# Attention scores on two half-height tiles in three passes instead of one full-height tile in four

### What does this kernel compute?

```python
x = x + xattn(layernorm(x), ctx, ctx, mask)      # x (4, 2048, 512), ctx (4, 154, 512), 16 heads of 32
#   q, k, v = per-head projections; attn = q @ k.T / sqrt(32), masked; p = softmax(attn)
#   out = (p @ v, heads side by side) @ Wo.T
x = x + ffn(layernorm(x))                        # 512 -> 2048 -> 512, each: x @ W + b + gated experts
```

### Which lines change?

q stays as it leaves PSUM: all 128 rows (four heads) of its high part in one slot of `qT`, of its low part in the other, one ScalarE copy and one VectorE subtraction for a group. The keys of four heads stand once, heads 0 and 1 in rows 0 to 63, heads 2 and 3 in rows 64 to 127, each pair block-diagonal over 2 x 154 columns. `score` makes three passes, and in each two matmuls over 64 rows, one for each pair of heads and PSUM bank. Group 0's keys take 4 copies and 4 subtractions in place of 8 each, the other groups 4 DMAs each; the GpSimd copies are gone. VectorE takes the first q ahead of the first row statistics. The diff, without the declarations and the narrower memsets:

```diff
@@ -154,7 +154,6 @@
     17: [("stats", 1, 3)],
 }
 POOL = {
-    0: [("key1",)],
     1: [("wv", 0), ("wv", 1)],
     2: [("wv", 2)],
     3: [("wv", 3)],
@@ -277,7 +276,8 @@
         wq = mem.place("wq", [P, G, 2, C, P], F32R)
         wq_raw = mem.over(wq_at, "wq_raw", [P, G, 2, C, P], F32)
         mem.place("w2_0_end", [P, 4 * (DZ - D)], F32)
-        keys = mem.place("keys", [P, G, 2, 2, PAIR], F32R)
+        keys = mem.place("keys", [P, G, 2, PAIR], F32R)
+        mem.place("sums_end", [P, G * 2 * PAIR], F32)
         pT_at = mem.at
         pT = mem.place("pT", [P, 2, 2, HG, TILE], F32R)
         left_at = mem.at
@@ -478,10 +477,8 @@
 
 
             for h in range(HG):
-                for half in range(2):
-                    first = half * HALF + h % 2 * DK
-                    yield (keys[first:first + DK, g, h // 2, :, h % 2 * KEYS:(h % 2 + 1) * KEYS],
-                           slice(h * DK, (h + 1) * DK))
+                rows = slice(h * DK, (h + 1) * DK)
+                yield keys[rows, g, :, h % 2 * KEYS:(h % 2 + 1) * KEYS], rows
 
         with nc.Block() as block:
 
@@ -505,9 +502,8 @@
                 for g in range(1, G):
                     sp.wait_ge(keys_zeroed, 1 if g < G // 2 else 2)
                     sp.wait_ge(lo["K"], g + 1)
-                    for nth, (place, rows) in enumerate(key_blocks(g)):
-                        if g > 1 or nth >= HG:
-                            sp.dma_start(raw(place), raw(k_parts[rows, g % 2, :, :])).then_inc(keys_placed[g], 16)
+                    for place, rows in key_blocks(g):
+                        sp.dma_start(raw(place), raw(k_parts[rows, g % 2, :, :])).then_inc(keys_placed[g], 16)
                     if g == 1:
                         sp.dma_start(mask_in[:, 1, :, :], mask_rows[1]).then_inc(loaded["mask1"], 16)
                         sp.dma_start(b_raw[:, :], Bb).then_inc(loaded["b"], 16)
@@ -564,19 +560,21 @@
                     if s == 0 and t == 0:
                         if g > 0:
                             pe.wait_ge(keys_placed[g], placed(g))
-                        if g == 1:
-                            pe.wait_ge(keys_pooled, HG)
-                    for p in range(2):
-                        if u == 0:
-                            pe.wait_ge(*((lo["K"], 1) if p else (key0_lo, 1)))
-                        if s == 0:
-                            pe.wait_ge(lo["Q"], 2 * number(("Q", t, g)) - 1 + p)
-                        if u > 0:
-                            pe.wait_ge(scores_read, pair(u - 1, p))
-                        for j in (HI, LO):
-                            last = pe.matmul(score_bank[p][:, 0:PAIR], qT[:, g % 2, p, s * P:(s + 1) * P],
-                                             keys[:, g, p, j, :], start=(j == HI), stop=(j == LO))
-                        last.then_inc(scores_full, 1)
+                    for nth, (i, j) in enumerate(PARTS):
+                        if s == 0 and nth == 0:
+                            pe.wait_ge(hi["Q"], number(("Q", t, g)))
+                        if u == 0 and nth < 2:
+                            pe.wait_ge(lo["K"] if j == LO else key0_hi, 1 if j == LO else HG)
+                        if s == 0 and i == LO:
+                            pe.wait_ge(lo["Q"], number(("Q", t, g)))
+                        for p in range(2):
+                            if u > 0 and nth == 0:
+                                pe.wait_ge(scores_read, pair(u - 1, p))
+                            own = slice(p * HALF, (p + 1) * HALF)
+                            last = pe.matmul(score_bank[p][:, 0:PAIR], qT[own, g % 2, i, s * P:(s + 1) * P],
+                                             keys[own, g, j, :], start=(nth == 0), stop=(nth == len(PARTS) - 1))
+                            if nth == len(PARTS) - 1:
+                                last.then_inc(scores_full, 1)
 
                 def transpose_probs(u):
                     s, group = u % SUB, u // SUB
@@ -671,8 +669,7 @@
 
 
                         signal = y1_copied if before[:2] == ("Y", 0) else freed[before[0]]
-                        pe.wait_ge(signal, MEANS[before[1]].stop if before[0] == "M" else
-                                   number(before) * (2 if before[0] == "Q" else 1))
+                        pe.wait_ge(signal, MEANS[before[1]].stop if before[0] == "M" else number(before))
 
 
                 def turn_x(t, s, place, a=None):
@@ -1095,12 +1092,10 @@
 
                             if g >= 3:
                                 act.wait_ge(keys_placed[g - 2], placed(g - 2))
-                                act.wait_ge(keys_pooled, HG)
                             last = copy(k_parts[:, g % 2, HI, :], psum[:, 0:KEYS])
                     elif a[0] == "Q":
                         g = a[2]
-                        copy(qT[0:HALF, g % 2, 0, :], psum[0:HALF, :]).then_inc(hi["Q"], 1)
-                        last = copy(qT[HALF:P, g % 2, 1, :], psum[HALF:P, :])
+                        last = copy(qT[:, g % 2, HI, :], psum[:, :])
                     elif a[0] == "V":
                         if a[1] == 0:
                             act.wait_ge(zeros, 2)
@@ -1458,22 +1453,18 @@
                     psum, n = bank_of(key), number(key)
 
                     if a != ("K", 0):
-                        dve.wait_ge(hi[a[0]], 2 * n - 1 if a[0] == "Q" else n - 1 if a[0] == "K" else n)
+                        dve.wait_ge(hi[a[0]], n - 1 if a[0] == "K" else n)
                     if a[0] == "K":
                         if a[1] == 0:
                             for nth, (place, rows) in enumerate(key_blocks(0)):
-                                dve.wait_ge(key0_hi, nth // 2 * 2 + 2)
+                                dve.wait_ge(key0_hi, nth + 1)
                                 last = less(place[:, LO, :], psum[rows, 0:KEYS], place[:, HI, :])
-                                if nth == HG - 1:
-                                    last.then_inc(key0_lo, 1)
                         else:
                             own = k_parts[:, a[1] % 2, :, :]
                             last = less(own[:, LO, :], psum[:, 0:KEYS], own[:, HI, :])
                     elif a[0] == "Q":
                         g = a[2]
-                        less(qT[HALF:P, g % 2, 0, :], psum[0:HALF, :], qT[0:HALF, g % 2, 0, :]).then_inc(lo["Q"], 1)
-                        dve.wait_ge(hi["Q"], 2 * n)
-                        last = less(qT[0:HALF, g % 2, 1, :], psum[HALF:P, :], qT[HALF:P, g % 2, 1, :])
+                        last = less(qT[:, g % 2, LO, :], psum[:, :], qT[:, g % 2, HI, :])
                     elif a[0] == "V":
                         for h in range(HG):
                             cols = psum[:, :].rearrange("p (g h k) -> p g h k", g=G, h=HG)[:, :, h, :]
@@ -1694,8 +1685,8 @@
                 for c in range(C):
                     prepare(("xT", 0, c))
                 take(("K", 0))
+                take(("Q", 0, 0, WHOLE))
                 prepare(("stats", 0, 0))
-                take(("Q", 0, 0, WHOLE))
                 prepare(("mask", 0))
                 for u in range(ALL_UNITS):
                     read_scores(u)
@@ -1874,15 +1865,6 @@
                         pool.wait_ge(whi["lora"], 1)
                         nc.gpsimd.tensor_tensor(ar[:, :, Q:Q + AR], ar_raw[:, :, :], raw(ar[:, :, 0:AR]),
                                                 ALU.subtract).then_inc(wlo["lora"], 1)
-                    elif what == "key1":
-
-                        pool.wait_ge(probs_normed, u + 1)
-                        pool.wait_ge(keys_zeroed, 1)
-                        pool.wait_ge(lo["K"], 2)
-                        for nth, (place, rows) in enumerate(key_blocks(1)):
-                            if nth < HG:
-                                nc.gpsimd.tensor_copy(place, raw(k_parts[rows, 1, :, :])).then_inc(keys_pooled, 1)
-                                pool.wait_ge(keys_pooled, nth + 1)
                     elif what == "y":
 
                         s = a[1]
```

More of the change, by code:

```diff
@@ L409, in build @@
         keys_placed = [sem(f"keys_placed{g}") for g in range(G)]
-        keys_pooled = sem("keys_pooled")
-        key0_hi, key0_lo = sem("key0_hi"), sem("key0_lo")
+        key0_hi = sem("key0_hi")
         zeros = sem("zeros")
@@ L455, in placed @@
         def placed(g):
-            return (HG if g == 1 else 2 * HG) * 16
+            return HG * 16
         def y_place(p, t, s):
@@ L1686, in add_y @@
                     nc.vector.tensor_tensor(rows, psum, rows, ALU.add).then_inc(y2_added, 1)
-                nc.vector.memset(raw(keys[:, 0:G // 2, :, :, :]), 0.0).then_inc(keys_zeroed, 1)
+                nc.vector.memset(raw(keys[:, 0:G // 2, :, :]), 0.0).then_inc(keys_zeroed, 1)
                 prepare(("centre", 0))
@@ L1920, in _ @@
                 nc.gpsimd.memset(normed[:, :, :], 0.0).then_inc(zeros, 1)
-                nc.gpsimd.memset(raw(keys[:, G // 2:G, :, :, :]), 0.0).then_inc(keys_zeroed, 1)
```

(1 more changed line is left out.)

### What did one profiled run look like?

How to read it: one execution, slowest core, us unless ns; L and a number is a source line. 1 busy time by engine, 2 the same in 40 slices (tenths; PEclk the granted TensorE clock), 3 DMA queues, 4 the chain that set the end, 5 groups by cost and what they waited for, 6 DMA issues and landing times.

```text
span 355.5 us, 5982 instructions; the slowest of 8 cores (352.4 to 355.5 us)
## 1 busy us (share of the span) xinstructions
PE 338.2 (95%) x1931; PEld 292.8 (82%) x1931; DVE 266.2 (75%) x713; ACT 183.2 (52%) x509; POOL 128.4 (36%) x160
## 2 busy tenths in 40 slices
PE   5869999999999999999999999999999999999996
PEld 5758887778888777878668999899898998999874
DVE  3978789998979995468878669396585775856746
ACT  2847999999987898256734032222331333221120
POOL 9147977777764666046500400300302003000000
PEclk9889999999999999999999999999999999999999
DMA  6992707300003012106001000304004021020006
GB/s 147 256 281 68 167 14 242 114 2 0 3 1 123 1 42 78 59 1 185 2 0 29 32 2 4 119 0 124 0 2 121 2 78 44 2 64 2 0 2 236
DMA packets 14703, 23.56 MB, mean 66 GB/s; under 512 B 3568, under 2 KB 5872, under 8 KB 14192
## 3 DMA queue, kind: packets, MB, share of 16 engines
q1 hardware_dynamic: 14672, 23.17, 21.9%
HBM read 20.28 MB, written 2.10 MB: 63 GB/s over the span
## 4 chain that ended last, share of the span: by engine, by line
PE 74%; DVE 11%; DMA 4%; ACT 4%; POOL 3%; issue 2%; SPq 2%; DVEq 0%; POOLq 0%; ACTq 0%
PE banks L897 23%; PE banks L735 22%; PE banks L664 15%; DVE probs L1508 4%; DMA wk_raw<-Wk 4%; PE banks L892 3%; PE banks L577 2%; PE banks L757 2%; PE banks L587 2%; DVE pT L1338 2%; ACT probs L1127 1%; PE banks L707 1%; SPq L494 1%; DVE xrow L1686 1%; POOL wk L1845 1%
## 5 line engine op out<-in xcount | busy, mean ns | idle before, releaser
L897 PEld LDWEIGHTS banks<-w2s,hid 128*128 128x128 f32 x576 | 76.4, 189 | 2.6
L897 PE MATMUL banks<-w2s,hid 128*128 128x270 f32 x576 | 77.7, 289 | 0.0
L1228 ACT ACTIVATE hid<-hid_raw 128x512 fp32r<-128x512 f32 x32 | 20.2, 633 | 93.9 <-DVE hid_raw L1568 93.9
L1952 POOL TENSOR_TENSOR w_raw<-w_raw 128x256 f32<-128x256 f32 x28 | 24.2, 865 | 116.0 <-DMA w_raw<-Wf 114.3
L1686 DVE TENSOR_TENSOR xrow<-banks,xrow 128x540 f32<-128x540 f32 (+1 forms) x64 | 45.0, 709 | 19.1 <-PE banks L897 18.4
L1127 ACT ACTIVATE probs<-probs,neg_top 128x154 f32<-128x154 f32 x128 | 52.5, 418 | 3.1 <-DVE neg_top L1508 3.0
L735 PE MATMUL banks<-xops,w1s 128*128 128x512 f32 x210 | 53.0, 393 | 0.0
L735 PEld LDWEIGHTS banks<-xops,w1s 128*128 128x128 f32 x210 | 38.3, 188 | 7.7 <-DVE hid_raw L1568 0.5
L1508 DVE CUSTOM_DVE_ANT_0 probs<-banks,bias,rstd 128x154 f32<-128x154 f32 x128 | 40.6, 373 | 4.4 <-PE banks L577 2.9
L1906 POOL TENSOR_TENSOR normed<-probs,inv_total 128x512 f32<-128x512 f32 x32 | 33.4, 1043 | 21.9 <-DVE inv_total L1517 21.7
L577 PE MATMUL banks<-keys,qT 128*128 128x308 f32 x128 | 27.6, 326 | 4.5 <-DVE qT L1338 2.7
(11 more groups left out here) (155 smaller groups left out, 603.7 us busy)
## 6 DMA issues: line engine op xcount, KB each, us to landing
w_raw<-Wf SPq DMA_DIRECT2D x16, 512.0 KB, 4.1
out<-xrow SPq DMA_DIRECT2D x8, 256.0 KB, 2.2
wq_raw<-Wq SPq DMA_DIRECT2D x4, 256.0 KB, 12.2
wk_raw<-Wk SPq DMA_DIRECT2D x4, 256.0 KB, 11.5
xT_raw<-xT SPq DMA_DIRECT2D x4, 256.0 KB, 8.1
xrow<-x SPq DMA_DIRECT2D x4, 256.0 KB, 12.3
wv_raw<-Wv SPq DMA_DIRECT2D x1, 1024.0 KB, 15.6
xT_raw<-xT SPq DMA_DIRECT2D x1, 1024.0 KB, 5.9
```

Source lines behind the costliest of these rows:

```text
L897: done = pe.matmul(y_place(p, t, s)[:, half, 0:DZ // 2], rows, w2(p, i, b)[:, cols], start=(i == 0 and m == 0), stop=(i == 1 and m == 2))
L1952: nc.gpsimd.tensor_tensor(own[:, to, :], own[:, one, :], own[:, two_, :], op).then_inc(w1_sums, 1)
```

### What were the times without the change?

| | |
|---|---|
| time, median of 3 | 356.86 us (356.1 to 357.0) |
| profiled execution, span of the slowest core | 355.5 us (cores 352.4 to 355.5) |
| TensorE matmul busy | 338.2 us (95%) |
| VectorE, ScalarE, GpSimd busy | 266.2 (75%), 183.2 (52%), 128.4 us (36%) |
| score matmuls (L577), x128 | 27.6 us busy |
| chain of waits, share of the span | TensorE 74%, VectorE 11%, DMA 4% (of it `wk_raw<-Wk` 4%), ScalarE 4%, GpSimd 3% |

### What did the forecast say?

TensorE was taken to set the pace, VectorE only from 60 to 80 us. Savings of 1 and 0.5 us, against 0 to +1 us for shape changes and 0.3 us in a few units, gave about -1 us: 355.8 us, range 351.5 to 362.

### Faster or slower?

The edit cost 1.3% of the run time.

The changed kernel takes 361.42 us (median of 4 runs, 360.26 to 363.02) against 356.82 us (median of 4; the table ahead has the first three of them): 1.013 times the time before, 95% interval 1.0106 to 1.0155, so 4.6 us slower. The profiled execution spans 359.4 us on its slowest core; the median core went from 354.0 to 357.2 us. All times are medians of undisturbed executions; one of the run with two full-height passes (391 us), one of the run with three (378 us) and one of the kernel before (391 us) fell in a slower state of the chip and are left out.

A forecast was written before the change was run, and what follows sets the result against it.

The forecast's parts named there:

- What bounds the kernel: Around the scores TensorE sets the pace, busy 19.86 of 20 us in attention's second half; VectorE leads only between 60 and 80 us.
- The tiles run side by side: In each unit's scores, six half-height matmuls take three slots instead of four matmuls at 0.142 us each, saving 0.14 us.
- The forecast's way to the slower side: Half-height score tiles run one after the other: 0.6 us more per unit, 12 us over 20 units, less 1.5 us savings: 367 us.
- The price of changing shape: Two shape changes per unit expose up to 0.16 us each; half taken as likely, so 0 to +1 us in all.
- the count of 16 units: Some 16 units were taken as limited by TensorE, so that shape changes less saved slots cost 0 to +1 us over them.
- The savings: Less VectorE and ScalarE q work saves perhaps 1 us where VectorE leads; fewer key copies save 0.5 us at the start.
- Both pairs full late, 0.3 us in a few units: At the scores, the first pair of heads fills as late as the second and needs both banks read: 0.3 us lost per unit.

### Why was the prediction wrong?

The forecast was 355.8 us in a range of 351.5 to 362, a small gain; the kernel takes 361.42 us and is slower by 4.6.

**The main cause.** TensorE loses time at each change between full-height and half-height matmuls, and the changed kernel changes twice in each of 32 units. The starts of its matmuls put the two changes at 0.35 us a unit, against 0.14 us that the tiles save. A second pair of changes in each unit, forced by moving one small matmul from ahead of the scores to between their passes, made the kernel 13.0 us slower, 0.41 us a unit. With full-height matmuls of the same number as before and all else as in the changed kernel (one of the three products left out) it took 0.9961 of the time before; with full-height matmuls for all three products, six a unit and no change of shape, 1.0166. The Trainium skill, "TensorEngine Tiling (Array Packing)", Tiling Modes (Key Properties), says that changing the tiling mode drains TensorE, while using another tile of the same mode does not. The trace agrees that a change costs time and another tile does not: two matmuls on different tiles start 3 ns apart, the first start behind the change comes 93 ns late and the second slot 244 ns after it, the third only 138 ns later. That the array runs empty in between can't be seen directly, since the ends of matmuls are modelled.

**What bounds the kernel: right for the later units.** The prediction had TensorE at the limit around the scores in the second half of the attention part; the loss per unit went straight into the time there, 0.21 us a unit from unit 20 to unit 28.

**The tiles run side by side: right.** Their matmuls start 3 ns apart and a slot takes 138 ns, so three slots (pairs of half-height matmuls) in place of four full-height matmuls save the 0.14 us that was forecast. The Trainium skill, "TensorE: Matmul & The Clock Gate", Part 3 (The mechanism), gives about 4 ns between starts on different tiles; the 3 ns here agree. The forecast's way to the slower side, tiles that run one after the other, did not happen.

**The price of changing shape: the step that failed.** The prediction bounded it from a matmul of 305 ns whose successor starts 142 ns later, 0.16 us exposed for each change, and then took half of the two, so that the unit stayed near 0.57 us and TensorE lost 0 to 1 us over some 16 units. The full bound, 0.33 us, is close to what was measured (0.35: 0.20 going to half height, 0.15 going back), and nothing in the profile before supported halving it. It is also paid around the scores, half of it in the matmul behind the first one of the new shape: the stretch from scores to transposes grew by 0.06 us only, the whole way by 0.2. And the count of 16 units was too low: between units 13 and 20 (63 to 84 us), where VectorE was thought to lead, the changed kernel lost 0.15 us a unit (21.87 against 20.82 us for seven), and between units 5 and 13 0.21 (30.11 against 28.43 us for eight), a part of it by the order of the pairs. Against the same copies and order with full-height matmuls in two passes, the changed kernel lost 3.8 us from unit 5 to unit 32 (97.72 against 93.88), in place of 0 to 1.

**The savings: the sum about right by luck, the place wrong.** Forecast were 1 us where VectorE leads and 0.5 at the start. Full-height matmuls with two passes and the changed kernel's copies were 2.2 us ahead of the kernel before at unit 5, and about 1.5 at the end: all of the gain lies in the start, and the middle gave some of it back. VectorE does 10.8 us less work in the changed kernel and between 20 us and the last scores only waits more for scores, 14.9 us in place of 2.9 (each on the slowest core): its shorter work brought no time.

**Both pairs full late, 0.3 us in a few units: right, but left out of the sum.** The run with full-height matmuls and two passes has the same order as the changed kernel and no change of shape. From the matmul ahead of the scores to the second transpose it took 1.74 us in unit 7, the kernel before 1.46; in unit 12 it was 1.73 against 1.46, in unit 19 1.74 against 1.51. Over units 5 to 13 it lost 1.0 us (29.41 against 28.43). The forecast's sum of about -1 us is the two savings and the middle of the loss by shape; with 0.3 us for three units it would have been about zero.

By the starts of the units (medians of the eight cores) the sum is this: the changed kernel is 1.4 us ahead at unit 5 and loses 4.8 us from there to unit 32, so it ends 3.3 us behind, and the median core of the profiled execution grew by 3.2 us. Of the 4.8 us, 3.8 are the difference to full height in two passes, that is the changes of shape less the saved matmul, and 0.9 the difference of that run to the kernel before, in which the order of the pairs stands. The spacings alone would give 0.2 us in each of the 27 units, 5.5 us in place of 3.8; the rest falls in waits that were there anyway, as ahead of unit 16 (0.85 us in the kernel before, 0.53 in the changed one). The slowest core lost 4.6 us; why more than the median one isn't settled. Taking the first q ahead of the row statistics on VectorE may have a part in it (with the old order the changed kernel took 360.64 us in place of 361.42, within the noise).

### What carries over to other kernels?

By these figures half-height tiles can pay only where TensorE stays in that shape for more matmuls (no run here tries it): one way in and out costs 0.35 us, as much as two and a half matmuls of 308 columns, and in a unit the tiles save only one slot of four. Before cutting a matmul to tiles, count the changes of shape in a period and not the columns, and look at the matmul before and the two behind the place. Where the array must stay full, a second use of idle rows (here high and low parts stacked, as in the kernel before) is the better way to fill it: four full-height matmuls a unit (356.8 us) beat six half-height ones (361.4). And with full-height matmuls, filling the two banks one after the other rather than both together was worth 0.2 to 0.3 us in the units in which TensorE waited for VectorE's reads.

### What did the runs show of the hardware?

- A change of shape is felt at two starts each way: 93 and 106 ns late going to half height, 91 and 57 ns late going back.
- A small full-height matmul of 64 columns ahead of the change cost 27 to 29 ns a unit, about 1 us in all, since the rest of it lay in the time lost by the change; the same matmul between half-height ones cost 0.42 us a unit over the changed kernel with the changes that it forces.
- Matmuls on two tiles ran side by side even when three for one tile were issued ahead of three for the other: in 24 of 32 units they started in pairs 10 ns apart, and the two that signal a full bank, third and sixth in the program, were together in the last pair. In the other eight, in seven of which the second bank was still being read, the three of the first tile started and signalled ahead of the others. The Trainium skill, "TensorE: Matmul & The Clock Gate", Part 3 (The mechanism), has matmuls start and end in program order; by the records of this run they did not keep that order across tiles in the 24 units, and the measurement decides.
